# A graph kernel on one core: two of the next node tile's edge blocks placed between the products of the node step

## The chip, the cores and the metric

The kernel runs on one core of one Trainium2 chip. The metric is device time in microseconds (us) of one execution. Three runs of the kernel before gave 3855.67, 3860.93 and 3863.43 us; the median is 3860.93 us.

## The reference

Two graph layers over 6,250 nodes (256 features) and 100,000 edges sorted by destination. Cut to what matters:

```python
# layer 0, for every edge e and self edge of a node
e   = relu(ea @ ee_w1 + ee_b1) @ ee_w2 + ee_b2      # 64 -> 256 -> 256
agg = segment_sum(x[src] + e, dst)
h   = (1 + eps) * x + agg
h   = relu(ln(h @ w1 + b1) * g1 + be1)              # 256 -> 1024
h   = relu(ln(h @ w2 + b2) * g2 + be2)              # 1024 -> 1024
y   = h @ w3 + b3                                   # 1024 -> 256
x1  = ln(x + relu(ln(x + y) * bn_g + bn_b))
# layer 1: attention of 4 heads over the same edges
Wh  = x1 @ W.T
out = ln(x1 + elu(segment_softmax_sum(Wh, att, src, dst)))
```

## The kernel before, in words

**Stages.** A first stage reads x, splits it into a high and a low part (`x_parts` in HBM), and makes a plan: for each of the 49 node tiles (128 nodes) the first edge tile (128 edges) and the number of blocks of `BLOCK` = 4 edge tiles that touch it. Then `edges_and_nodes` computes layer 0 and the table for layer 1; this is the stage that the change edits. `attention` and `output_norm` follow and stay as they are.

**Blocks.** Edges are sorted by destination and destinations crowd at low node numbers. By the input's own indices the 49 node tiles take 29, 12, 10, 8, 7, 7, 6, 6 blocks, then five tiles take 5, twelve take 4, twenty-three take 3 and the last takes 2: 229 blocks in all. A block has two pairs of edge tiles. For each pair q, ScalarE rounds the edge attributes (`high`), VectorE takes the rest (`low`), TensorE makes the hidden layer in four matmuls (`hidden`), ScalarE and VectorE split its relu into two parts (`relu`, `hid_rest`), VectorE makes the one-hot matrix of destinations (`hit`, from `rel`), and TensorE adds rows and hidden parts into `ps_sum` in eight matmuls (`add_up`). Work runs one pair ahead: the block body is `hidden(1)`, `add_up(0)`, `hidden(2)`, `add_up(1)`, and the ScalarE part of block n reads the edge attributes of block n+1, so it waits for block n+1 to have landed.

**Rows and lists.** For each block SyncE loads the source indices and the edge attributes, GpSimd (POOL) issues four indirect gathers of 128 rows of 2 KB, and SyncE relays the landing with one semaphore (`landed`, line 638). There are `SLOTS` = 8 slots. SyncE loads block n+`LOOK` (`LOOK` = 5) when block n has landed and when block n+LOOK-SLOTS = n-3 has been added up (`free`).

**Order.** Every engine runs its own instruction list in order, written by hand. `pipeline` runs `body(i)` for i = 0 to 52. `body(i)` starts with a loop over all blocks of node tile i (`blocks(i)`), opened by a matmul into `ps_sum` (line 736) and closed by another (line 746). Behind it stands the node step: the products and transposes of tiles i-1 (w1), i-2 (w2), i-3 (w3) and i-4 (the table), interleaved. TensorE's part ends with the w3 product, then the next tile's opening matmul stands. VectorE and ScalarE have nothing of the blocks in the step.

**Start.** SyncE issues the weight loads (lines 374 to 380) right behind the last write of `x_parts`, and only then waits for these writes to land. TensorE waits for all weights and for the attention columns of `gat_w` before the first block loop.

## Time and profile before

| what | value |
|---|---|
| median of three runs | 3860.93 us |
| the profiled execution | 3850.51 us |
| its span (first to last instruction) | 3845.7 us |
| PE busy | 3076.2 us (80%) |
| DVE busy | 2377.1 us (62%) |
| ACT busy | 1838.8 us (48%) |
| POOL busy | 1942.2 us (51%) |
| mean granted TensorE clock | 0.946 |

The profiled execution is 10.4 us below the median. PE is TensorE, DVE is VectorE, ACT is ScalarE, POOL is GpSimd, SP is SyncE. The 40 slices of the page show PE at 8 to 9 tenths up to slice 25 and at 7 tenths from slice 27 on, where the attention stage runs. Slices 3 to 6, where POOL and the DMA engines are busiest, are those of the node tiles with many blocks.

### The profile page before, as it was taken

Reading aid. Unit: us, or ns where it says so; the run is one execution under the profiler, and the core shown is the slowest. Engines: PE = TensorE matmul, PEld = TensorE weight load, DVE = VectorE, ACT = ScalarE, POOL = GpSimd, SP = SyncE. Lnnn points to the kernel's source line nnn. Section 1 sums busy time; section 2 is a strip of 40 time slices with the busy share of each in tenths; the row PEclk is TensorE's granted clock in tenths of the full one; section 3 lists DMA queues with packets and bytes.
Section 4 is the critical chain, followed back from the end, with each engine's and each line's share of the span. In section 5 each row is a group of like instructions: output and inputs, shape, how many; then the busy total and the mean of one; then the engine's idle time right before and its main releaser. Section 6 shows DMA issues by size and latency. Waiting matters only on the chain. (4 is left out here: it accounts for less than half of the span.)

```text
span 3845.7 us, 78729 instructions
## 1 busy us (share of the span) xinstructions
PE 3076.2 (80%) x15284; PEld 2202.7 (57%) x15285; DVE 2377.1 (62%) x7407; ACT 1838.8 (48%) x5752; POOL 1942.2 (51%) x1961
## 2 busy tenths in 40 slices
PE   0678899999999999999999999377777777777760
PEld 0566666666666656656565665266666566665640
DVE  5555555555555554545555454577777777787766
ACT  1334444444444444444444444266666666666653
POOL 2777544443433332322323230377777777777762
PEclk9999999999999999999999999699989998999975
DMA  9999766665554453544435352233333333333333
GB/s 301 257 260 259 195 166 165 149 149 148 147 131 124 128 141 99 128 114 107 124 101 131 98 122 54 69 102 103 103 103 104 102 103 103 103 104 104 104 103 115
DMA packets 357240, 511.77 MB, mean 133 GB/s; under 512 B 106582, under 2 KB 172892, under 8 KB 357212
## 3 DMA queue, kind: packets, MB, share of 16 engines
q0 software_dynamic: 182592, 376.43, 39.0%
q1 hardware_dynamic: 146396, 109.24, 10.9%
q10 hardware_dynamic: 28224, 25.80, 2.2%
q14 instruction: 20, 0.16, 0.0%
q8 instruction: 8, 0.13, 0.0%
HBM read 477.22 MB, written 34.05 MB: 133 GB/s over the span
## 5 line engine op out<-in xcount | busy, mean ns | idle before, releaser
L675 POOL DMA_INDIRECT xg<-x_parts,idx x948 | 915.5, 966 | 1364.4 <-DMA idx<-in_srcT 1102.6
L1262 POOL DMA_INDIRECT sums<-wh_table,gidx x960 | 971.0, 1012 | 308.0 <-issue 286.6
L759 PE MATMUL ps_w<-w2s,arena 128*128 128x512 f32 x1568 | 711.4, 597 | 37.4 <-ACT arena L893 37.4
L1410 PE MATMUL ps_att<-sums,hits_r 128*128 128x260 f32 x1870 | 532.2, 420 | 0.0
L724 PE MATMUL ps_sum<-xg,edge_hits 128*128 x1832 | 417.5, 310 | 114.2 <-DVE edge_hits L1028 112.0
L1304 ACT ACTIVATE sums<-sums 128x64 f32<-128x64 f32 x1880 | 487.9, 337 | 6.1
L759 PEld LDWEIGHTS ps_w<-w2s,arena 128*128 128x128 f32 x1568 | 286.9, 190 | 343.6 <-issue 283.8
L874 ACT ACTIVATE hid_high<-ps_hid 128x512 fp32r<-128x512 f32 x459 | 272.9, 594 | 380.3 <-PE ps_hid L709 378.8
L1020 DVE SCALAR_TENSOR_TENSOR hid_low<-ps_hid,hid_high 128x512 fp32r<-128x512 f32 x459 | 316.0, 688 | 179.3 <-ACT hid_high L874 167.5
L1410 PEld LDWEIGHTS ps_att<-sums,hits_r 128*128 128x128 f32 x1870 | 369.2, 214 | 46.7
L724 PEld LDWEIGHTS ps_sum<-xg,edge_hits 128*128 128x128 f32 x1832 | 293.1, 191 | 171.0 <-issue 161.9
L707 PE MATMUL ps_hid<-ee_whl,ea_high 128*128 128x256 f32 x918 | 262.1, 307 | 153.1 <-DVE ea_low L1013 109.7
L1058 DVE TENSOR_TENSOR arena<-ps_w,b_all 128x512 f32<-128x512 f32 x196 | 135.5, 691 | 282.9 <-PE ps_n L751 203.1
L707 PEld LDWEIGHTS ps_hid<-ee_whl,ea_high 128*128 128x128 f32 x918 | 176.5, 192 | 200.0 <-issue 166.9
L869 ACT ACTIVATE ea_high<-ea 128x256 fp32r (+1 forms) x460 | 189.9, 413 | 174.8 <-SPq L638 125.6
L727 PE MATMUL ps_sum<-hid_low,edge_hits 128*128 128x256 f32 x916 | 260.1, 284 | 0.0
L726 PE MATMUL ps_sum<-hid_high,edge_hits 128*128 128x256 f32 x916 | 260.1, 284 | 0.0
L709 PE MATMUL ps_hid<-ee_whb,ea_low 128*128 128x256 f32 x918 | 240.5, 284 | 0.0
L1013 DVE TENSOR_TENSOR ea_low<-ea,ea_high 64x256 fp32r<-64x256 f32 x460 | 189.0, 411 | 74.8 <-ACT ea_high L869 70.5
L901 ACT ACTIVATE arena<-arena,powers 128x1 f32<-128x1 f32 x196 | 52.7, 291 | 358.7 <-DVE arena L1067 337.4
L1028 DVE TENSOR_TENSOR edge_hits<-iota_row,edge_rel 128x256 fp32r<-128x256 f32 x458 | 191.8, 419 | 28.1
L1128 DVE COPY score_dst<-ps_x 128x4 f32 (+1 forms) x49 | 7.9, 162 | 321.6 <-ACT arena L970 321.6
(209 smaller groups left out, 5504.8 us busy)
## 6 DMA issues: line engine op xcount, KB each, us to landing
ea<-in_eaT SPq DMA_DIRECT2D x474, 128.0 KB
sums<-wh_table,gidx POOLq DMA_INDIRECT x960
xg<-x_parts,idx POOLq DMA_INDIRECT x948
arena<-in_x ACTq DMA_DIRECT2D x98, 128.0 KB, 2.0
wh_table<-arena ACTq DMA_DIRECT2D x49, 130.0 KB, 1.9
staged<-in_x SPq DMA_DIRECT2D x7, 896.0 KB, 11.4
x_parts<-x_high SPq DMA_DIRECT2D x7, 896.0 KB, 9.0
x_parts<-x_low SPq DMA_DIRECT2D x7, 896.0 KB, 8.5
```

The lines of the kernel that those rows point to most:

```text
L675: g.indirect_dma_start(xg[:, BLOCK * u + k, :], None, e["x_parts"].bitcast(F32R), bass.IndirectOffsetOnAxis(ap=idx[u][:, k:k + 1], axis=0) ...
L707: t_.matmul(ps_hid[q % 2][:, k, :], ea_high[:, q % 2, tile], e["ee_whl"][:, :], start=True, stop=False)
L709: mm = t_.matmul(ps_hid[q % 2][:, k, :], ea_low[:, q % 2, tile], e["ee_whb"][:, :], start=False, stop=True)
L724: t_.matmul(ps_sum[:, 0:D], hits, row[:, part * D:(part + 1) * D], start=False, stop=False)
L726: t_.matmul(ps_sum[:, D:], hits, hid_high[:, q, k, :], start=False, stop=False)
L727: mm = t_.matmul(ps_sum[:, D:], hits, hid_low[:, q, k, :], start=False, stop=False)
L759: mm = t_.matmul(to, rowsT[:, k, :], weights[:, k, :], start=(k == 0), stop=(k == n - 1))
L874: a.activation(hid_high[:, q % 2, :, :] if SPLIT_HID else hid[:, q % 2, :, :], ps_hid[q % 2][:, :, :], ACT.Relu).then_inc(hid_set, 1)
L1020: v.scalar_tensor_tensor(hid_low[:, q % 2, :, :], ps_hid[q % 2][:, :, :], 0.0, hid_high[:, q % 2, :, :].bitcast(F32), ALU.max, ALU.subtrac ...
L1262: g.indirect_dma_start(rows_by_slot[:, GROUP * u + k, :], None, e["table"], bass.IndirectOffsetOnAxis(ap=idx[u][:, k:k + 1], axis=0)).then ...
L1304: ins = a.activation(row[:, 0:C], row[:, 0:C], ACT.Copy, scale=row[:, C:GROW])
L1410: mm = t.matmul(ps_sum[p % 2][:, :, :], hits[:, at, :], whg[:, at, :, :], start=(k == 0), stop=(k == GROUP - 1))
```

## The change

Two of each node tile's blocks leave the block loop. They are issued inside the node step of the tile before (`follows(i)`), pair by pair between the products, on PE, ACT and DVE. The loop runs the remaining blocks (`Fori(AHEAD_BLOCKS, count)`); the plan gives each tile at least three blocks, so the last tile takes 3 instead of 2. The first tile's two ahead blocks run before the pipeline, ahead of PE's wait for the weights. `SLOTS` becomes 4 and `LOOK` 3: block n+3 is loaded when block n has landed and block n-1 has been added up. The weight loads are issued once the writes of `x_parts` have landed; the two rows of attention weights are loaded into a piece of the node step's own buffers at the start of the stage. The opening and closing matmuls read 128 rows of two tensors instead of 32 rows of one. On DVE the sum `h_set` stands ahead of the statistics of `a1`; on ACT some square roots and DMA issues change places.

```diff
-SLOTS = 8
-LOOK = 5
+SLOTS = 4
+LOOK = 3
+AHEAD_BLOCKS = 2
@@ Pairs
     def loop(self, i):
         self.eng.reg_load(self.left, self.plan[0:1, COUNT_ROW[BLOCK], bass.ds(i, 1)])
-        return self.eng.Fori(0, self.eng.snap(self.left, min_val=1, max_val=EDGE_TILES))
+        return self.eng.Fori(AHEAD_BLOCKS, self.eng.snap(self.left, min_val=AHEAD_BLOCKS + 1, max_val=EDGE_TILES))
@@ first stage, SyncE
-                sp.wait_ge(loaded, 16 * 9)
+                for q in range(2):
+                    sp.wait_ge(high_out[q], 16 * len(range(q, BATCHES, 2)))
+                    sp.wait_ge(low_out[q], 16 * len(range(q, BATCHES, 2)))
+                sp.wait_ge(loaded, 16 * 7)
                 for to, of in [(ee_w2s, ee_w2), (w1s, w1), (w2s, w2), (w3s, w3), (gat_w, gat_wT)]:
...
-                for q in range(2):
-                    sp.wait_ge(high_out[q], 16 * len(range(q, BATCHES, 2)))
-                    sp.wait_ge(low_out[q], 16 * len(range(q, BATCHES, 2)))
@@ first stage, plan
+                    if size == BLOCK:
+                        chain.step(v.tensor_scalar(plan[0:1, row, 0:NODE_TILES], plan[0:1, row, 0:NODE_TILES],
+                                                   AHEAD_BLOCKS + 1, None, ALU.max))
@@ edges_and_nodes
+        def follows(i):
+
+            return not isinstance(i, int) or i + 1 < NODE_TILES
@@ SyncE
+            for to, of in zip(att_rows, (e["att_src"], e["att_dst"])):
+                sp.dma_start(to, of.rearrange("(o n) -> o n", o=1).to_broadcast([P, D])).then_inc(att_in, 16)
@@ TensorE
-            def blocks(i):
-                if past(i):
-                    pe.wait_ge(h0_used, i)
-                    pe.wait_ge(edge_set, i)
-                t_.matmul(ps_sum[:, :], e["ones_r"][0:32, :], e["self_parts"][0:32, :], start=True, stop=False)
-                with pairs.loop(i):
+            def pair(q):
+                if q == 0:
                     pairs.begin(range(0, 4))
-                    hidden(1)
-                    add_up(0)
-                    hidden(2)
-                    add_up(1)
+                hidden(q + 1)
+                add_up(q)
+                if q == UNIT - 1:
                     pe.reg_add(at_slot, at_slot, BLOCK)
                     pe.reg_mod(at_slot, at_slot, SLOTS * BLOCK)
                     pairs.end()
-                t_.matmul(ps_sum[:, :], e["ones_r"][32:64, :], e["self_parts"][32:64, :], start=False,
+
+            def begin_node(n):
+                if past(n):
+                    pe.wait_ge(h0_used, n)
+                    pe.wait_ge(edge_set, n)
+                t_.matmul(ps_sum[:, :], e["ones_r"][:, :], e["self_high"][:, :], start=True, stop=False)
+
+            def last_blocks(i):
+                with pairs.loop(i):
+                    pair(0)
+                    pair(1)
+                t_.matmul(ps_sum[:, :], e["ones_r"][:, :], e["self_low"][:, :], start=False,
                           stop=True).then_inc(sum_closed, 1)
@@ TensorE, body
                     turn_half(a1, 1).then_inc(a1_t[1], 1)
+                if follows(i):
+                    begin_node(i + 1)
+                    pair(0)
                 if runs(i, 0):
                     pe.wait_ge(edge_c, i + 1)
...
                     product(ps_w[0], a1T, e["w2s"][:, :, half(0)], range(KH), KH).then_inc(a2_mm[0], 1)
+                if follows(i):
+                    pair(1)
...
                     turn_half(a2, 1).then_inc(a2_t[1], 1)
+                if follows(i):
+                    pair(0)
                 if runs(i, 2):
                     product(ps_w[1], a1T, e["w2s"][:, :, half(1)], range(3, 6), KH)
...
                     product(ps_w[1], a1T, e["w2s"][:, :, half(1)], range(6, 8), KH).then_inc(a2_mm[1], 1)
+                if follows(i):
+                    pair(1)
@@ ScalarE, body
                     copied(edge_sumT, ps_e[:, 0, :]).then_inc(edge_c, 1)
+                if follows(i):
+                    slot = begin_block()
+                    high(2, slot)
...
                     scaled(a1T, 1, e["g1s"], e["be1s"]).then_inc(a1_c[1], 1)
...
+                if follows(i):
+                    relu(1)
...
                     scaled(a2T, 0, e["g2s"], e["be2s"]).then_inc(a2_c[0], 1)
+                if follows(i):
+                    slot = begin_block()
+                    high(2, slot)
@@ VectorE, body
+                if follows(i):
+                    first_tile(i + 1)
+                    slot = begin_block(i + 1)
...
                     leave(i - 2, not past(i, 2), 0, a2_mm, e["b2_all"], a2, a2_t, a2_out)
+                if follows(i):
+                    hid_rest(2)
+                    end_block()
+                    slot = begin_block(i + 1)
+                    low(2, slot)
+                    hid_rest(1)
+                    hit(1)
+                    low(3, slot)
...
                     leave(i - 2, not past(i, 2), 1, a2_mm, e["b2_all"], a2, a2_t, a2_out)
+                if follows(i):
+                    hid_rest(2)
+                    end_block()
```

TensorE's list of the node step, from the first half's transposes of `a1` on, in the kernel before (`ps_n` takes the transposes, `ps_e` the edge product, `ps_w` the wide products):

```order
L751 MATMUL ps_n<-ident,arena 128x128 x4
L751 MATMUL ps_e<-ident,arena 128x128 x2
L759 MATMUL ps_w<-w1s,arena 128x512 x4
L751 MATMUL ps_n<-ident,arena 128x128 x4
L759 MATMUL ps_e<-ee_w2s,arena 128x256 x2
L759 MATMUL ps_w<-w2s,arena 128x512 x8
```

And in the changed kernel, from the second half's transposes on (line 758 is the opening matmul of the next tile, 719 and 721 are `hidden`, 735 is the first of `add_up`):

```order
L769 MATMUL ps_n<-ident,arena 128x128 x4
L758 MATMUL ps_sum<-self_high,ones_r 128x512
L214 ISA
L719 MATMUL ps_hid<-ee_whl,ea_high 128x256
L721 MATMUL ps_hid<-ee_whb,ea_low 128x256
L719 MATMUL ps_hid<-ee_whl,ea_high 128x256
L721 MATMUL ps_hid<-ee_whb,ea_low 128x256
L218 REGISTER_ALU
L731 ISA
L735 MATMUL ps_sum<-xg,edge_hits 128x256
```

The opening matmul and the first pair of the next tile now stand between these transposes and the edge product; three more pairs follow further down.

VectorE's list around the bias sum of the first half of `a2` (line 1058), in the kernel before:

```order
L1058 TENSOR_TENSOR arena<-ps_w,b_all 128x512
L1128 ISA
L1128 COPY score_dst<-ps_x 128x4
L1058 TENSOR_TENSOR arena<-ps_w,b_all 128x512
L1064 BN_STATS arena<-arena 128x6 x2
```

And in the changed kernel, where line 1125 is that sum (here the names carry their buffers' numbers):

```order
L1125 TENSOR_TENSOR arena1<-ps_w0,b2_all 128x512
L1079 SCALAR_TENSOR_TENSOR hid_low<-ps_hid0,hid_high 128x512
L1107 ISA
L1109 REGISTER_ALU
L224 ISA
L1100 ISA
L1100 TENSOR_TENSOR edge_rel<-dst_cols,node_base 128x4
L218 REGISTER_ALU x2
L1087 TENSOR_TENSOR edge_hits<-iota_row,edge_rel 128x256
```

The rest of one block and the start of the next stand behind the sum, ahead of the second sum of the same tile.

## Rows read from the trace of the kernel before

**Rows 1.** Windows: us, busy of PE, PEld, DVE, ACT, POOL (instructions), granted clock, DMA share, GB/s

```profile
200.00:400.00 200.00, 160.67 (x908) 127.00 (x908) 113.81 (x271) 75.14 (x161) 150.55 (x157) 0.95 1.07 257
...
2000.00:2200.00 200.00, 186.72 (x815) 120.52 (x814) 102.69 (x285) 87.29 (x205) 57.70 (x60) 1.00 0.44 112
```

**Rows 2.** Timeline of PE, one trip of three blocks: start, us, operation, [idle before]

```profile
1983.53 0.50 PE L746 MATMUL ps_sum<-self_parts,ones_r 32*128 32x512 f32 x1
...
1990.56 7.13 PE L759 MATMUL ps_w<-w2s,arena 128*128 128x512 f32 x16 [0.73 <-ACT arena L893]
...
2010.57 0.39 PE L707 MATMUL ps_hid<-ee_whl,ea_high 128*128 128x256 f32 x1
...
2012.15 0.54 PE L724 MATMUL ps_sum<-xg,edge_hits 128*128 x2 [0.84 <-DVE edge_hits L1028]
...
2015.05 0.36 PE L707 MATMUL ps_hid<-ee_whl,ea_high 128*128 128x256 f32 x1
...
2016.15 0.55 PE L724 MATMUL ps_sum<-xg,edge_hits 128*128 x2 [0.38 <-DVE edge_hits L1028]
...
2017.24 0.28 PE L707 MATMUL ps_hid<-ee_whl,ea_high 128*128 128x256 f32 x1
...
2018.61 0.28 PE L727 MATMUL ps_sum<-hid_low,edge_hits 128*128 128x256 f32 x1
2019.01 0.36 PE L707 MATMUL ps_hid<-ee_whl,ea_high 128*128 128x256 f32 x1
...
2022.78 0.50 PE L746 MATMUL ps_sum<-self_parts,ones_r 32*128 32x512 f32 x1
```

**Rows 3.** Timeline of DVE, second half of the same step and the loop's entry

```profile
2005.77 0.16 DVE L1128 COPY score_dst<-ps_x 128x4 f32 x1 [6.69 <-ACT arena L970]
...
2011.27 0.16 DVE L1040 TENSOR_TENSOR edge_rel<-dst_cols,node_base 128x4 f32 x1 [1.61 <-issue]
```

**Rows 4.** Groups of the page: the longest part of a pair on ACT and on DVE

```profile
L874 ACT ACTIVATE hid_high<-ps_hid 128x512 fp32r<-128x512 f32 x459 | 272.9, 594 | 380.3 <-PE ps_hid L709 378.8
L1020 DVE SCALAR_TENSOR_TENSOR hid_low<-ps_hid,hid_high 128x512 fp32r<-128x512 f32 x459 | 316.0, 688 | 179.3 <-ACT hid_high L874 167.5
```

**Rows 5.** Timeline of ACT in the same step

```profile
1989.01 1.50 ACT L893 ACTIVATE arena<-ps_n,be1s,g1s 128x128 f32<-128x128 f32 x4 [2.02 <-PE ps_n L751]
```

**Rows 6.** Groups of POOL, 120 to 250 us: count, busy us, mean ns, idle before

```profile
L675 POOL DMA_INDIRECT xg<-x_parts,idx x103 | 100.2, 973 | 31.4 <-issue 28.4 <-DMA idx<-in_srcT 3.0
```

**Rows 7.** Line 638, SyncE's relay of a landed block, 116 to 300 us

```profile
L638 SPq EVENT_SEMAPHORE  x36: 27/28/28, 118.2 to 295.6; - x36
```

**Rows 8.** Timelines of POOL, ACT, SP and PE around the landing of one block

```profile
137.61 1.14 POOL L675 DMA_INDIRECT xg<-x_parts,idx  x1 [0.30 <-issue]
...
143.28 0.42 ACT L869 ACTIVATE ea_high<-ea 128x256 fp32r x1 [2.86 <-SPq L638]
...
143.37 0.34 SPq L628 DMA_DIRECT2D idx<-in_srcT  x1
...
146.47 0.28 PE L727 MATMUL ps_sum<-hid_low,edge_hits 128*128 128x256 f32 x1
...
146.73 0.94 POOL L675 DMA_INDIRECT xg<-x_parts,idx  x1 [0.30 <-DMA idx<-in_srcT]
```

**Rows 9.** Timelines of SP and POOL where the gathers had stopped

```profile
401.84 0.34 SPq L628 DMA_DIRECT2D idx<-in_srcT  x1
...
404.35 0.94 POOL L675 DMA_INDIRECT xg<-x_parts,idx  x1 [6.22 <-DMA idx<-in_srcT]
```

**Rows 10.** DMA issues of the page: KB each, median us to landing

```profile
x_parts<-x_low SPq DMA_DIRECT2D x7, 896.0 KB, 8.5
```

**Rows 11.** Timeline of PE: the closing matmuls of tiles 0, 3 and 48

```profile
258.61 0.50 PE L746 MATMUL ps_sum<-self_parts,ones_r 32*128 32x512 f32 x1
...
429.15 0.50 PE L746 MATMUL ps_sum<-self_parts,ones_r 32*128 32x512 f32 x1
...
2332.71 0.49 PE L746 MATMUL ps_sum<-self_parts,ones_r 32*128 32x512 f32 x1
```

More of the change, by code:

```diff
@@ L722, in add_up @@
                     row = xg[:, bass.ds(slot + (UNIT * q + k), 1), :].rearrange("p o d -> p (o d)")
-                    for part in range(2):
-                        t_.matmul(ps_sum[:, 0:D], hits, row[:, part * D:(part + 1) * D], start=False, stop=False)
+                    t_.matmul(ps_sum[:, 0:D], hits, row[:, 0:D], start=False, stop=False)
+                    t_.matmul(ps_sum[:, 0:D], hits, row[:, D:], start=False, stop=False)
                     if SPLIT_HID:
@@ L846, in _ @@
             hidden(0)
+            begin_node(0)
+            for _ in range(AHEAD_BLOCKS):
+                pair(0)
+                pair(1)
             pe.wait_ge(weights_in, 16 * e["WEIGHTS"])
@@ L875, in relu, with begin_block, end_block, whole_block @@
                              ACT.Relu).then_inc(hid_set, 1)
-            def blocks(i):
-                with pairs.loop(i):
-                    pairs.begin(range(0, 5))
-                    slot = bass.ds(act.snap(ahead, min_val=0, max_val=SLOTS - 1), 1)
-                    high(2, slot)
-                    relu(1)
-                    high(3, slot)
-                    relu(2)
-                    act.reg_add(ahead, ahead, 1)
-                    act.reg_mod(ahead, ahead, SLOTS)
-                    pairs.end()
+            def begin_block():
+                pairs.begin(range(0, 5))
+                return bass.ds(act.snap(ahead, min_val=0, max_val=SLOTS - 1), 1)
+            def end_block():
+                act.reg_add(ahead, ahead, 1)
+                act.reg_mod(ahead, ahead, SLOTS)
+                pairs.end()
+            def whole_block():
+                slot = begin_block()
+                high(2, slot)
+                relu(1)
+                high(3, slot)
+                relu(2)
+                end_block()
             def scaled(to, n, scale, shift):
@@ L910, in body @@
                     act.dma_start(xa, rows(e["x"], i)).then_inc(xa_in, 16)
-                    blocks(i)
+                    with pairs.loop(i):
+                        whole_block()
                     if past(i):
@@ L939, in body @@
                 if runs(i, 1):
+                    act.wait_ge(a1_var, i)
+                    root(mv1).then_inc(a1_std, 1)
+                if follows(i):
+                    high(3, slot)
+                if runs(i, 1):
                     act.wait_ge(a1_set, i)
                     normed(a1, mv1).then_inc(a1_n, 1)
+                if follows(i):
+                    relu(2)
+                    end_block()
                 if runs(i, 0):
@@ L963, in body @@
                     scaled(a2T, 1, e["g2s"], e["be2s"]).then_inc(a2_c[1], 1)
+                if runs(i, 4):
+                    t = i - 4
+                    act.wait_ge(x1_set, t + 1)
+                    act.dma_start(rows(e["x1_dram"], t), x1).then_inc(x1_stored, 16)
+                if follows(i):
+                    relu(1)
+                    high(3, slot)
                 if runs(i, 4):
@@ L991, in _ @@
             relu(0)
+            for _ in range(AHEAD_BLOCKS):
+                whole_block()
             act.wait_ge(weights_in, 16 * e["WEIGHTS"])
@@ L1081, in body @@
                 if runs(i, 0):
-                    blocks(i)
+                    with pairs.loop(i):
+                        whole_block(i)
                     dve.wait_ge(xa_in, (i + 1) * 16)
@@ L1096, in body @@
                 if runs(i, 1):
-                    for n in range(2):
-                        leave(i - 1, not past(i, 1), n, a1_mm, e["b1_all"], a1, a1_t, a1_out)
+                    leave(i - 1, not past(i, 1), 0, a1_mm, e["b1_all"], a1, a1_t, a1_out)
+                if follows(i):
+                    low(2, slot)
+                if runs(i, 1):
+                    leave(i - 1, not past(i, 1), 1, a1_mm, e["b1_all"], a1, a1_t, a1_out)
+                if follows(i):
+                    hid_rest(1)
+                    hit(1)
                 if runs(i, 4):
```

124 lines of the change are left out of this document (71 added, 53 removed).

## The prediction

> **What bounds the kernel now.** I read the windows first. From about 400 to 2330 us TensorE is busy 187 of 200 us at full granted clock, with POOL at 58 and the DMA share at 0.44 [rows 1]: TensorE bounds this stage, and what counts is where it stands still. From 120 to 400 us the DMA share is 1.07 and POOL is busy 151 of 200 us [rows 1]: there the gathers bound. The attention stage (2450 us on) has no instruction of the change; I leave it at its time.
>
> The timeline of one trip of a tile with three blocks comes next [rows 2]. A trip is 2022.78 - 1983.53 = 39.25 us. The node step, with the next tile's opening, takes 1983.53 to 2010.57 = 27.04 us; the three blocks take 12.21 us. Inside the step TensorE stands once, 0.73 us, for ScalarE. Inside the blocks it stands in each one: a block starts every 2019.01 - 2015.05 = 3.96 us, but its second pair is 2017.24 to 2018.73 = 1.49 us of matmuls (the last one starts at 2018.61 and the next could start 0.12 us later), and the first pair is at most 2.19 - 0.38 = 1.81 us. I take 1.57 us for a pair, 3.14 us for a block; the other 0.82 us is waiting for the one-hot matrix and the loop's own branch. The first block of a loop is worse, 2010.57 to 2015.05 = 4.48 us, as VectorE enters its loop late (1.61 us idle with nothing to wait for [rows 3]).
>
> **The steady trips.** Two blocks leave the loop (2 x 3.96 = 7.92 us) and come back as four pairs in the step (6.28 us); the loop's first-block wait stays, as one block is left there. The 0.73 us wait goes: the first pair and the opening matmul now stand ahead of it, and ScalarE's scaling, 1989.01 to 1990.51 [rows 5], then ends before TensorE asks. With its ramp that wait is about 0.85 us. So a trip changes by -7.92 + 6.28 - 0.85 = -2.5 us, to 36.75 us.
>
> This holds if ScalarE and VectorE bring each pair's parts in time. I laid the new lists out by hand from the closing matmul (0) on, each operation at its mean of the page; the longest parts of a pair are 0.59 us on ScalarE and 0.69 us on VectorE [rows 4]. VectorE: first one-hot matrix done at 3.1 us, needed at 6.2. `low` and `hid_rest` of the first pair done at 8.3, needed by the second pair at about 16. The edge sum `h_set` at 12, needed at 17. The bias sum of `a2` waits for the transposes at 17.3, behind it `hid_rest` and the second block's one-hot matrix, done at 19.5, needed at 21. Last `hid_rest` at 23.6, needed at 27.8. ScalarE: `a2T`'s first half done at 19.0, needed at 20.1. The tight places have about 1 us each. VectorE has the room: in the second half of the step it is idle 6.69 us in one wait [rows 3]. What queues behind a late pair is the whole rest of the step on that engine, so a wait there is paid by TensorE once the 1 us is used up. The added register load on VectorE's sequencer, the 128 rows of the opening matmul (512 columns as before) and the changed order of `h_set` I cost at nothing; the same room hides them, and without it they would cost some 0.3 us a trip.
>
> 35 tiles of three and four blocks (tiles 13 to 47): 35 x -2.5 = -88 us. Five tiles of five blocks: their third loop block asks for rows whose slot came free only 3.5 us ahead of the loop, which just fits; 5 x -2.4 = -12 us. The last tile gets a third block: 36.75 against 26.6 + 8.7 = 35.3, +1.4 us.
>
> **The room for four blocks.** Before, a block's load starts as soon as the block five ahead of it lands. Gathers come at (100.2 + 31.4)/103 x 4 = 5.11 us a block [rows 6], and landings agree: (295.6 - 118.2)/35 = 5.07 us [rows 7]. Now block n+3 is loaded when n has landed and n-1 is added up. From the landing of one block [rows 8]: a block's last gather ends at 138.75, the block is seen at 143.28, 4.5 us later (I take 4, as other landings come sooner); the block before it is added up at 146.59, 3.3 us on, because its last pair waits for the next block's attributes; a list issued at 143.37 releases POOL at 146.7, 3.3 us (2.5 us where the queue is idle, 401.84 to 404.35 [rows 9]). So POOL may start block n+3 at 4 + 3.3 + 0.3 + 3.3 = 10.9 us after it ended block n, while it is busy with two others for 10.2 us. The period becomes (5.1 + 10.9)/3 = 5.35 us instead of 5.11. Below: 4 us may be 3, then nothing is lost. Above: under a full queue a landing took 8.5 us [rows 10]; with that in place of 4 the period is 6.85 us.
>
> Tiles 0 to 3 hold 59 blocks, closed at 429.15 before [rows 11]: 59 x 0.24 = +14 us. Their node steps used to be bridged by eight landed blocks; with four, POOL runs dry in the steps of tiles 1 and 2, and I add +6 us. The start moves little: SyncE waits for the last `x_parts` write before the weights (a queue idle for some 2 us) and issues two small loads ahead of the first list (0.45 us each): +3.5 us on the first gather. The first two blocks ahead of the weights wait only for gathers.
>
> Tiles 4 to 7 (7, 7, 6, 6 blocks) become ring-bound at the end of their loops. The slot of the first loop block is free at 4.3 us, its successor lands at 4.3 + 0.3 + 2.5 + 4.9 + 3.5 = 15.5 us, and the fourth loop block asks at 12.8: 2.7 us of wait, some 2 more for a fifth. With 2.5 us saved and these paid, tiles of six come out even and tiles of seven lose 2.2 us each: +4.4 us.
>
> **The sum.** +3.5 + 14 + 6 + 4.4 - 12 - 88 + 1.4 = -71 us, against the profiled execution's 3850.5: 3780 us. The median shown lies 10.4 us higher, so I predict 3790 us for a median, 0.982 of before. This likeliest case by itself runs from 3765 to 3815 us.
>
> One rule speaks to the size of the ring. The row shows 4.5 us from the end of a gather's issue to the landing seen [rows 8]. The Trainium skill (DMA: Bandwidth & Descriptors, section Anatomy of one DMA, SWDGE path) gives 2.0 us plus the bytes at 436 GB/s for one transfer, an estimate of 2.6 us for these 256 KB. By that rule the ring would keep up with POOL and the +14 us would be nothing; the row is slower, with the queue full, and I go by the row.
>
> **Rivals.**
> 1. Better: the ring costs nothing and the first-block wait shrinks. For it: POOL's and the ring's 10.2 and 10.9 us are nearly equal; VectorE loads one register fewer at the loop's entry (part of the 1.61 us in rows 3). Against it: the one-hot matrix is still made after the entry. Pairs at the 1.49 us of rows 2 and 0.5 us off the entry give -3.3 us a trip, 40 x -0.8 = -32, and -20 from the ring: 3738 us.
> 2. Worse in the step: the two in-order lists deliver late. For it: margins of about 1 us; relu, scale and root share ScalarE, and every wait passes on. Against it: half-idle engines [rows 3]. At 0.5 us for each of four pairs a trip saves only 0.5 us: 40 x 2 = +80, 3870 us. At 0.2 us a pair, 3822 us. It decides against the change from 0.45 us a pair on.
> 3. Slower by the ring: four slots starve the gathers. Its place is the start to 430 us and the ends of loops of five blocks or more. At the 6.85 us of the upper bound: 59 x 1.5 = +88 more, and 2.9 us more in each of tiles 4 to 12, +26: 3904 us. It decides from a period of about 6.5 us on. Against it: fewer gathers in flight make the queue shorter, and 8.5 us was for 896 KB writes.
> 4. The change does not do what it says: the pairs in the step move the wait from the loop to the step's end and a trip stays at 39.25 us. Then only the ring and the start remain, +28 us: 3889 us.
>
> **How the numbers follow.** Forecast 0.52 (3765 to 3815); rival 1 0.22 (3720 to 3765); rival 2 0.15, of which two thirds stay below the time before; rival 3 0.07, rival 4 0.04. The range that leaves out about 2 in 10 is 3740 to 3845. Below 3853 us, faster by over 0.2% (about what a measurement here can tell from no change): 0.52 + 0.22 + 0.10 + 0.03 of rival 3's weak form = 0.87. Of the 0.13 left, 0.03 lies within 0.2% and 0.10 is slower.
>
> **What would show each step.** Trips of three blocks, closing matmul to closing matmul, at 36.75 us instead of 39.25, with no idle at the w2 product. In the step four pairs of about 1.5 us; rival 2 shows as idle of TensorE ahead of lines of `add_up` or of the transposes there. Line 638's relay in the first 250 us every 5.35 us (5.1: rival 1; over 6: rival 3), and the closing of tile 3 at about 453 us instead of 429. ScalarE waiting for the relay in tiles of six and seven blocks. The closing of tile 48 at about 2262 us instead of 2332.71 [rows 11]. I am wrong if the stage after 2450 us, unchanged in code, changes its length by more than a few us, or if the steady trip is not within 1 us of 36.75.

## The result, and the profile after

The changed kernel takes 3932.65 us (median of 4 runs, 3927.19 to 3937.97) against 3859.11 us (4 runs of the kernel before, 3855.67 to 3863.43). The ratio is 1.019 (95% interval 1.0172 to 1.0208): slower by 1.9%, where 3790 us and a gain of 1.8% were forecast, outside the range of 3740 to 3845. The profiled execution took 3937.97 us, its span is 3936.1 us, 90.4 us more than the span of the kernel before.

The windows of the changed kernel, for the two stretches of [rows 1] (busy us of PE, PEld, DVE, ACT, POOL, then granted clock, DMA share, GB/s):

```profile
200.00:400.00 200.00, 134.82 (x703) 118.32 (x704) 87.84 (x207) 54.56 (x122) 111.78 (x117) 0.80 0.81 194
2000.00:2200.00 200.00, 193.44 (x900) 131.42 (x899) 116.10 (x327) 95.15 (x225) 65.20 (x68) 1.00 0.49 125
```

The second stretch is better than before: 193 of 200 us of TensorE are busy. The first is worse on every engine, and also on the DMA (0.81 against 1.07): nothing is at its limit there, so something waits for something in turn. The closing matmuls of tiles 0, 3 and 48 in the timeline of PE, which answer to [rows 11]:

```profile
312.68 0.39 PE L764 MATMUL ps_sum<-self_low,ones_r 128*128 128x512 f32 x1
...
538.25 0.51 PE L764 MATMUL ps_sum<-self_low,ones_r 128*128 128x512 f32 x1
...
2397.10 0.40 PE L764 MATMUL ps_sum<-self_low,ones_r 128*128 128x512 f32 x1
```

So tile 3 closes 109.1 us later than before (forecast +24). The loss still grows to 153.6 us at tile 12 (closed at 1029.90 us, before at 876.29); only from there on does the change catch up, and tile 48 is 64.4 us late. One trip of three blocks, closing to closing, beside [rows 2]:

```profile
2076.73 0.40 PE L764 MATMUL ps_sum<-self_low,ones_r 128*128 128x512 f32 x1
...
2083.57 1.02 PE L777 MATMUL ps_e<-ee_w2s,arena 128*128 128x256 f32 x4
2084.43 7.03 PE L777 MATMUL ps_w<-w2s,arena 128*128 128x512 f32 x16
2107.89 0.47 PE L719 MATMUL ps_hid<-ee_whl,ea_high 128*128 128x256 f32 x1
...
2109.45 0.38 PE L735 MATMUL ps_sum<-xg,edge_hits 128*128 x1 [0.73 <-DVE edge_hits L1087]
...
2112.34 0.40 PE L764 MATMUL ps_sum<-self_low,ones_r 128*128 128x512 f32 x1
```

It takes 2112.34 - 2076.73 = 35.61 us, not 39.25 and not the 36.75 of the forecast. The idle ahead of the w2 product is gone; the one-hot matrix of the loop's first block is what TensorE still waits for (0.73 us).

The group of SyncE's report of a landed block (line 648 now), from 118 to 300 us; then ScalarE's group that waits for it and the gathers, both from the page (of ScalarE busy us, mean ns, idle before it, released by; of the gathers count and median us from issue to landing):

```profile
L648 SPq EVENT_SEMAPHORE  x26: 27/28/28, 122.8 to 295.5; - x26
```

```profile
L900 ACT ACTIVATE ea_high<-ea 128x256 fp32r (+1 forms) x462 | 192.1, 416 | 481.1 <-SPq L648 462.7
```

```profile
xg<-x_parts,idx POOLq DMA_INDIRECT x940, 3.7
```

26 reports in 172.7 us are one every 172.7/25 = 6.91 us, against 5.07 [rows 7] and the 5.35 of the forecast. Over the kernel ScalarE waits 462.7 us for this report; before it was 125.6.

**Why 6.9 us.** One round of it, from the timelines of POOL, ACT, PE and SP of the changed kernel:

```profile
178.07 0.94 POOL L687 DMA_INDIRECT xg<-x_parts,idx  x1 [0.30 <-issue]
179.22 0.42 ACT L900 ACTIVATE ea_high<-ea 128x256 fp32r x1 [3.72 <-SPq L648]
183.11 0.41 PE L739 MATMUL ps_sum<-hid_low,edge_hits 128*128 128x256 f32 x1
183.88 0.34 SPq L638 DMA_DIRECT2D idx<-in_srcT  x1
184.42 1.14 SPq L640 DMA_DIRECT2D ea<-in_eaT  x2
186.32 0.42 ACT L900 ACTIVATE ea_high<-ea 128x256 fp32r x1 [4.10 <-SPq L648]
187.45 0.94 POOL L687 DMA_INDIRECT xg<-x_parts,idx  x1 [2.59 <-DMA idx<-in_srcT]
```

Call the block reported at 179.22 n. SyncE's list is: report n, wait until n-1 is added up, load n+3, report n+1. The report of n lets ScalarE make `ea_high`, without which the last pair of block n-1 can't be added up; that is done at 183.11 + 0.41 = 183.52. Only then is SyncE's wait over; it issues the load, 183.88 to 185.56, and then comes to the report of n+1, which releases ScalarE at 186.32. The last gather of n+1 was issued from 178.07 to 179.01, 7.3 us before that release. With the median of 3.7 us from issue to landing it was in at about 181.8 us, so the report came some 4 us after its rows (an estimate from these two rows). The round is 4.3 + 0.4 + 2.4 = 7.1 us, and no transfer of rows stands in it: the report of n+1 waits until n-1 is added up, and that waits for the report of n. POOL, at the end of it, runs dry for 2.59 us here, as its next list was issued so late.

### The profile page after: what moved, and what is told of

Read it like the earlier page. It is cut to its first block and busy times, and to the rows that moved or that the text cites. A ratio compares the mean times of both kernels' runs of the same rounds, so it can differ in the third digit from the quotient of the medians.

```text
span 3936.1 us, 78537 instructions
## 1 busy us (share of the span) xinstructions
PE 3080.1 (78%) x15308; PEld 2280.3 (58%) x15309; DVE 2373.2 (60%) x7414; ACT 1822.8 (46%) x5756; POOL 1935.8 (49%) x1953
## 5 line engine op out<-in xcount | busy, mean ns | idle before, releaser
L687 POOL DMA_INDIRECT xg<-x_parts,idx x940 | 900.5, 958 | 1541.1 <-DMA idx<-in_srcT 1317.0
L719 PE MATMUL ps_hid<-ee_whl,ea_high 128*128 128x256 f32 x922 | 326.1, 372 | 300.0 <-ACT ea_high L900 181.5
L900 ACT ACTIVATE ea_high<-ea 128x256 fp32r (+1 forms) x462 | 192.1, 416 | 481.1 <-SPq L648 462.7
L719 PEld LDWEIGHTS ps_hid<-ee_whl,ea_high 128*128 128x128 f32 x922 | 195.0, 212 | 349.5 <-ACT ea_high L900 200.0
L735 PE MATMUL ps_sum<-xg,edge_hits 128*128 x920 | 304.9, 331 | 65.4 <-DVE edge_hits L1087 55.6
L736 PE MATMUL ps_sum<-xg,edge_hits 128*128 x920 | 280.9, 305 | 0.0
L739 PE MATMUL ps_sum<-hid_low,edge_hits 128*128 128x256 f32 x920 | 279.3, 304 | 0.0
L738 PE MATMUL ps_sum<-hid_high,edge_hits 128*128 128x256 f32 x920 | 278.6, 303 | 0.0
L721 PE MATMUL ps_hid<-ee_whb,ea_low 128*128 128x256 f32 x922 | 261.3, 302 | 0.0
L735 PEld LDWEIGHTS ps_sum<-xg,edge_hits 128*128 128x128 f32 x920 | 191.9, 209 | 107.2 <-issue 105.2
L721 PEld LDWEIGHTS ps_hid<-ee_whb,ea_low 128*128 128x128 f32 x922 | 196.2, 213 | 25.6 <-issue 22.2
```

Of the source, the lines that this page charges most:

```text
L687: g.indirect_dma_start(xg[:, BLOCK * u + k, :], None, e["x_parts"].bitcast(F32R), bass.IndirectOffsetOnAxis(ap=idx[u][:, k:k + 1], axis=0) ...
L719: t_.matmul(ps_hid[q % 2][:, k, :], ea_high[:, q % 2, tile], e["ee_whl"][:, :], start=True, stop=False)
L721: mm = t_.matmul(ps_hid[q % 2][:, k, :], ea_low[:, q % 2, tile], e["ee_whb"][:, :], start=False, stop=True)
L735: t_.matmul(ps_sum[:, 0:D], hits, row[:, 0:D], start=False, stop=False)
L736: t_.matmul(ps_sum[:, 0:D], hits, row[:, D:], start=False, stop=False)
L738: t_.matmul(ps_sum[:, D:], hits, hid_high[:, q, k, :], start=False, stop=False)
```

## The experiments

Ratios are to the kernel before, run beside each experiment on the same chip. Its median was between 3852.82 and 3859.94 us in the five groups of runs, so a difference of two medians from different groups is good to about 7 us; lengths of stretches are from the profiled executions.

### The old ring under the new step

```diff
-SLOTS = 4
-LOOK = 3
+SLOTS = 8
+LOOK = 5
```

(with the plan's shift from slots to rounds, 2, back at 3). Eight slots fit into SBUF beside the rest of the change.

> The changed kernel with the old ring: eight slots and gathers five blocks ahead, everything else of the change kept. Theory A (the ring of four, through SyncE's order, cost the 150 us of the first 1000 us; the step merged with two blocks gains on every trip): the closing of tile 3 comes back to 429 us within 10 us, tile 12 to 876 or a little less, trips of three blocks stay at 35.6 us, SyncE is done before the stage ends so that the barrier follows the last product within 5 us; the whole takes about 3740 us, 3720 to 3770. Rival B (the merged step itself is what slowed the tiles of five and more blocks, by its order of waits): trips of five blocks stay near 50 us and of seven near 60, and the whole stays above 3820 us.

3698.68 us, ratio 0.960 (0.9584 to 0.9616). Its report group and closings of tiles 3, 39, 40 and 48:

```profile
L648 SPq EVENT_SEMAPHORE  x36: 27/28/28, 119.5 to 297.3; - x36
```

```profile
425.99 0.40 PE L764 MATMUL ps_sum<-self_low,ones_r 128*128 128x512 f32 x1
...
1848.04 0.40 PE L764 MATMUL ps_sum<-self_low,ones_r 128*128 128x512 f32 x1
...
1883.64 0.40 PE L764 MATMUL ps_sum<-self_low,ones_r 128*128 128x512 f32 x1
...
2168.37 0.40 PE L764 MATMUL ps_sum<-self_low,ones_r 128*128 128x512 f32 x1
```

The period is back at (297.3 - 119.5)/35 = 5.08 us, and tile 3 closes 3 us ahead of before. Every trip, of three to seven blocks, is 3.6 to 4.0 us shorter than before (tiles 4 to 47: 1706.8 against 1868.3 us, 44 x 3.67), so the step merged with two blocks costs the long tiles nothing. The time is 21 us below theory A's range, which had not given the long tiles the full gain. Rival B is out. The ring of four costs 3932.65 - 3698.68 = 234 us by the medians (243 us by the profiled spans).

### The report ahead of the wait

```diff
                 for u in range(SLOTS):
-                    relay(u)
+                    relay((u + 1) % SLOTS)
                     free()
                     load(u + LOOK)
```

(one report ahead of the loop, and its counts raised one block earlier; still four slots).

> Four slots as in the changed kernel; SyncE reports block n+1 as landed before it waits for the slot of block n-1 and issues load n+3, no longer behind both. Theory A (the report stands behind the wait and the load, 4.6 + 2.5 us, though the packets are long in): the period of tiles 0 to 3 falls from 7.0 to 5.0-5.6 us per block, the closing of tile 3 from 538 to 430-470, and the whole to about 3810 us (3780 to 3840). Rival C (four slots are too few for the gathers' own latency, whoever reports it): the period stays at 6.5 us or more and the whole within 20 us of 3933.

3806.66 us, ratio 0.9876 (0.986 to 0.9893): another order of the same instructions gives back 126 of the 234 us, as theory A had it, and the kernel with four slots is 1.2% faster than the one before. By the profiled spans it is 132 us: 39 up to tile 3, 22 in tiles 4 to 7, 35 in tiles 8 to 12 and 38 in the tiles behind them, less 2 after the last. From tile 8 on its trips are those of eight slots, to 0.2 us (43.5 us for five blocks). But the period is (298.0 - 118.3)/28 = 6.42 us, not the 5.0 to 5.6 of theory A, and tile 3 closes at 498.90 us. Its report group, and one block from load to report (timelines of SP, POOL and ACT):

```profile
L648 SPq EVENT_SEMAPHORE  x29: 27/28/28, 118.3 to 298.0; - x29
```

```profile
188.82 0.34 SPq L638 DMA_DIRECT2D idx<-in_srcT  x1
...
192.63 0.94 POOL L689 DMA_INDIRECT xg<-x_parts,idx  x1 [0.68 <-issue]
...
196.36 1.03 POOL L689 DMA_INDIRECT xg<-x_parts,idx  x1 [0.30 <-issue]
...
201.58 0.42 ACT L902 ACTIVATE ea_high<-ea 128x256 fp32r x1 [3.56 <-SPq L648]
```

Now the load of n+3 stands behind the report of n+1, so it is two reports ahead, not three. From load to its block's report are 201.58 - 188.82 = 12.8 us; over two that is 6.4 us, the period measured. Rival C's latency is there, spread over two periods; that the list's order and not the number of slots makes it two is read from the list, and no run tries four slots with the load issued earlier. From the last gather's end to the report seen are 201.58 - 197.39 = 4.2 us, near the 4.5 of [rows 8] and the 4 that the prediction took. The estimate of 2.6 us there, worked out from what the Trainium skill states (DMA: Bandwidth & Descriptors, section Anatomy of one DMA, SWDGE path), is not what these traces show: this report, and the 3.7 us of the changed kernel's page, stay above it, and neither figure decided.

### The ring alone

The kernel before with `SLOTS = 4`, `LOOK = 3` and the shift of 2, nothing else.

> The kernel before with the ring of the changed one and nothing else: four slots, gathers three ahead. Theory A (a report can be only one block ahead of what has been added up, and comes 2.5 us behind it): tiles 0 to 3 take 7.0 us per block as in the changed kernel (closing of tile 3 at 530-550), and the bursts of three blocks also get longer, by about 3 us for the second and third block each, so that trips of three blocks take 44-46 us; the whole 4150 to 4350 us. Rival D (the ring only costs where gathers set the pace, in tiles 0 to 3 or so): trips of three blocks stay at 39.2 us and the whole is about 3970 us.

4445.27 us, ratio 1.1509 (1.1456 to 1.1562), above theory A's range. Closings of two tiles of three blocks, and ScalarE's last two waits for the report in the loop of that trip:

```profile
2535.88 0.79 PE L746 MATMUL ps_sum<-self_parts,ones_r 32*128 32x512 f32 x1
...
2584.16 0.61 PE L746 MATMUL ps_sum<-self_parts,ones_r 32*128 32x512 f32 x1
```

```profile
2572.08 0.42 ACT L869 ACTIVATE ea_high<-ea 128x256 fp32r x1 [3.54 <-SPq L638]
...
2579.93 0.42 ACT L869 ACTIVATE ea_high<-ea 128x256 fp32r x1 [5.35 <-SPq L638]
```

Tile 3 closes at 546.34, near the 538.25 of the changed kernel, and rival D falls: trips of three blocks take 45 to 48 us (theory A had 44 to 46), 6 to 9 more than before. The loop asks for reports 3.96 us apart [rows 2], and here they come 7.85 us apart. In the changed kernel two of the blocks lie in the step and begin at 2082.15 and 2096.52, the third at 2107.89; over 11 us apart the reports have time, and the same ring costs nothing in a trip of three. The merged step thus hid most of what the ring costs (234 against 592 us).

### The surplus loads at the end

```diff
                     product(ps_x[:, 0:D], a2T, e["w3s"], range(KH), KH).then_inc(y_mm, 1)
+                if isinstance(i, int) and i == NODE_TILES - 1:
+                    pe.sem_inc(sum_mm, SLOTS * UNIT)
...
             pipeline(pe, body)
-            pe.sem_inc(sum_mm, SLOTS * UNIT)
```

> The changed kernel, but TensorE lets SyncE's last surplus loads go at the end of the step in which the last node tile was closed, not after the last step. Theory A (the surplus loads and gathers wait for TensorE's last count and hold the barrier after the stage for 13 us): SyncE's last load comes 60 us or more before the barrier, the barrier follows TensorE's last product within 5 us instead of 17, and the whole is 13 us (8 to 16) shorter than the changed kernel, about 3920. Rival E (the barrier is held by something else, a store or the exchange of semaphores): barrier still 15-17 us behind the last product, no change.

TensorE's closing count is given as soon as the last tile's step is done, not after the last step. 3918.91 us, ratio 1.0167 (1.015 to 1.0184): 13.7 us less than the changed kernel by the medians. The changed kernel's last load and last gather of the stage, TensorE's last product and the first gather of the next stage; then the same of this one:

```profile
2495.70 2.13 PE L777 MATMUL ps_x<-gat_w,arena 128*128 128x264 f32 x4 [0.47 <-ACT arena L934]
...
2496.10 0.34 SPq L638 DMA_DIRECT2D idx<-in_srcT  x1
...
2502.37 0.94 POOL L687 DMA_INDIRECT xg<-x_parts,idx  x1 [0.30 <-issue]
...
2543.53 1.19 POOL L1357 DMA_INDIRECT sums<-wh_table,gidx  x1 [15.28 <-DMA sums<-run_breaks]
```

```profile
2416.09 0.34 SPq L638 DMA_DIRECT2D idx<-in_srcT  x1
...
2492.06 2.13 PE L777 MATMUL ps_x<-gat_w,arena 128*128 128x264 f32 x4 [0.47 <-ACT arena L935]
...
2527.36 1.19 POOL L1358 DMA_INDIRECT sums<-wh_table,gidx  x1 [15.36 <-DMA sums<-run_breaks]
```

From the start of the last product to the first gather of the next stage are 47.8 us in the one, 35.3 in the other (35.7 in the kernel before). Blocks are loaded in whole rounds of the ring, so some surplus ones come last (232 blocks for 230). With four slots SyncE waits, for the last of them, for a block that never comes, and gets on only with TensorE's closing count, at 2496. The stretch is 12.5 us shorter without that wait; theory A holds.

### One block in the step instead of two

Eight slots; the second pair(0) and pair(1) of the step and their parts on ScalarE and VectorE are left in the loop (`AHEAD_BLOCKS = 1`).

> Eight slots and the changed step, but only one block (two pairs, the ones ahead of the e_mm product and behind the first w2 product) is taken into the step; two or more stay in the loop. Theory A (what a block in the step saves is its waits in the loop, 3.96 - 2.85 = 1.1 us, and the stand ahead of the first w2 product with its slow ramp, 1.4 us, goes with the first pair): trips of three blocks take 36.7 us against 35.6 with two blocks and 39.23 before; the whole is about 50 us above the eight-slot version, 3735 to 3760. Rival B (each block brings the same 1.8 us, the stand is not the first pair's): trips of 37.4 us, the whole 3765 to 3790.

3762.13 us, ratio 0.9751 (0.9732 to 0.977).

```profile
1909.22 0.39 PE L764 MATMUL ps_sum<-self_low,ones_r 128*128 128x512 f32 x1
...
1937.52 0.47 PE L719 MATMUL ps_hid<-ee_whl,ea_high 128*128 128x256 f32 x1
...
1946.45 0.40 PE L764 MATMUL ps_sum<-self_low,ones_r 128*128 128x512 f32 x1
```

A trip is 37.23 us: 2.0 us from the first block, 1.6 from the second. The time lies just above theory A's range and below rival B's, the trip nearer to rival B. The parts say more. With 1.42 us a pair, the step without its pairs is 28.30 - 2.84 = 25.5 us here, and 31.16 - 5.68 = 25.5 with two blocks, against 27.04 before: the stand goes wholly with the first pair, as theory A says. But the loop keeps 8.93 us for two blocks, where 12.21 us were for three, so the first block taken out saves only 3.28 us there, less than the 3.96 us of a block. The loop's first block has become longer: 5.25 us (1937.52 to 1942.77), against 4.48 before [rows 2] and 4.45 with two blocks in the step. Why is open.

### Three attempts at the loop's first block

The one-hot matrix of the loop's first pair made in the step (e6), then also its `ea_high` and `ea_low` (e9), then also the normalising of a2 moved out of the way into the next step (e12), all with eight slots. In all three the engines concerned no longer enter their loop for a tile of three blocks: a branch leads around it and the one block left stands behind it. The core of the first, on VectorE:

```diff
                     hid_rest(2)
                     end_block()
+                    place_block(i + 1)
                 if runs(i, 2):
                     spread(i - 2, a2, st2, mv2, a2_out, a2_var)
```

> Eight slots, two blocks in the step; VectorE also makes the one-hot matrix of the loop's first pair in the step, before the statistics of a2, and no longer after it has entered its loop. Theory A (the wait of 0.73 us for this matrix is what the first loop block has over the others): the wait goes, the next one, for ea_low of the following pair, is about 0.6 us shorter than the old and its ramp, so trips of three blocks take 34.8 to 35.2 us and the whole 3665 to 3685. Rival B (ScalarE and VectorE are both late there, the wait only moves): trips stay at 35.6 us and the whole within 8 us of 3699.

> As the one-hot version, and ScalarE also makes ea_high, VectorE ea_low, of the loop's first block in the step, ahead of the normalising of a2. Theory A (what made the one-hot version slower is ea_high, which stands on ScalarE behind the 1.25 us normalising, and that in turn behind VectorE's statistics, now 0.6 us later): TensorE's 1.17 us wait for ea_high in the loop goes, the loop block takes 3.3 to 3.9 us against 5.1 there and 4.45 with eight slots, trips of three blocks 34.5 to 35.3 us, the whole 3640 to 3690. Rival B (the later statistics of a2 hurt the next step, whoever makes ea_high): trips stay above 36.5 us and the whole above 3725.

> As the run e9, but ScalarE normalises a2 (1.25 us) in the next step, where it is idle for 3.9 us behind the first pair's relu, and no longer between the step and the loop; the root for it stays. Theory A (the wait only moved in e6 and e9, because in the in-order list the relu of the loop's pair stands behind this normalising, which itself waits for VectorE's statistics; TensorE's 2.23 us wait for the second one-hot matrix is that): the wait goes, TensorE stands less than 0.5 us in the loop block, trips of three blocks take 34.2 to 35.0 us, the whole 3635 to 3675, below the eight-slot version's 3699. Rival B (something else in the step has become late): trips stay at or above 35.6 us and the whole above 3695.

3751.71, 3763.74 and 3702.17 us; ratios 0.9728 (0.9712 to 0.9744), 0.9764 (0.9748 to 0.978) and 0.9592 (0.9576 to 0.9608). e6 comes out slower than either of its theories had it, and in e9 and e12 rival B's numbers came. None is faster than eight slots as they are (e12's ratio is the same within the intervals, its trips are 0.3 us longer); each removed its wait and got another. TensorE's wait in its last block, in e6 and in e9; and for e12 the same with ScalarE's rows ahead of it:

```profile
1926.36 0.36 PE L720 MATMUL ps_hid<-ee_whl,ea_high 128*128 128x256 f32 x1 [1.17 <-ACT ea_high L901]
```

```profile
2018.40 0.39 PE L736 MATMUL ps_sum<-xg,edge_hits 128*128 x1 [2.23 <-DVE edge_hits L1105]
```

```profile
1928.35 0.29 ACT L948 ACTIVATE arena<-arena,powers 128x1 f32<-128x1 f32 x1 [2.12 <-DVE arena L1171]
1928.86 0.35 ACTq L957 DMA_DIRECT2D arena<-in_x  x1
1930.03 0.60 ACT L906 ACTIVATE hid_high<-ps_hid 128x512 fp32r<-128x512 f32 x1 [1.38 <-PE ps_sum L740]
...
1931.91 0.38 PE L736 MATMUL ps_sum<-xg,edge_hits 128*128 x1 [1.43 <-DVE edge_hits L1106]
```

In e6 `ea_high` stands behind the normalising of a2, which stands behind VectorE's later statistics; in e9 the relu takes its place in that queue. The waits are only a part of it, as one trip of e6 and one of the eight-slot version show (columns as in [rows 1]):

```profile
1891.13:1928.51 37.38, 35.86 (x161) 24.36 (x161) 20.39 (x57) 16.67 (x40) 11.58 (x13) 0.96 0.47 120
...
1848.04:1883.64 35.60, 34.52 (x162) 23.48 (x161) 20.34 (x58) 16.67 (x40) 12.02 (x13) 1.00 0.49 130
```

With the same work TensorE is busy for 1.34 us more in e6, at a granted clock of 0.96 instead of 1.00: most of the 1.78 us that its trip is longer. In three trips of e9 the clock is 0.95 to 0.98, in e12 it is 1.00 again. With the normalising away (e12) the wait for the pair's second one-hot matrix is still 1.43 us. The profile names line 740 for the relu, but what it needs, the pair's hidden products, ended by 1929.05. Between the root (ended 1928.64) and the relu ScalarE's sequencer issues a DMA (0.35 us), loads the block count (0.28 us) and branches around its loop, 1.4 us in all; VectorE then waits for this relu. That these steps between the node step and the loop's block are the floor is read from the trace, not tried. Trips of three take 37.2, 37.5 and 35.9 us on average.

### Six slots

`SLOTS = 6`, `LOOK = 4`, rounds by a multiplication and a shift.

> Six slots, gathers four ahead, all else as changed; SyncE's wait for a slot then asks for block n-2, not n-1 (eight slots: n-3). Theory A (the loss of four slots is that this wait asks for a block that is added up only 4.6 us after the landing seen, which holds the next report; a block one earlier is already added up): period of tiles 0 to 3 at 5.1 to 5.4 us, closing of tile 3 at 426 to 445 us, and as 234 blocks are rounded up to, the surplus loads again wait for TensorE's last count, +10 to 13 us at the barrier: the whole 3705 to 3740. Rival C (it is the number of gathers in flight that counts, in proportion): tile 3 closes half-way, 470 to 490 us, and the whole is about 3800.

3717.17 us, ratio 0.9637 (0.9621 to 0.9653). The report group:

```profile
L649 SPq EVENT_SEMAPHORE  x36: 27/28/28, 118.1 to 295.7; - x36
```

The period is (295.7 - 118.1)/35 = 5.07 us and tile 3 closes at 426.12, as with eight: asking for one block earlier, SyncE's wait is no longer one. Rival C is out. This run has both one block more between the gather and the wait and one gather more ahead, so it doesn't say which of the two is enough. The 18.5 us above eight slots are surplus loads again (55.3 against 35.5 us from TensorE's last product to the next stage). They are more than the 10 to 13 expected; by the count of 234 blocks for 230 two loads are held there, not one.

### The weights later, and the attention stage

The kernel before with SyncE's waits for the last writes of `x_parts` ahead of the weights:

> The kernel before, with one edit: SyncE issues the loads of the weights after the last write of x_parts, not before it. Theory A (the start is bound by splitting x and the first gathers, the weights are not needed before 250 us): closing of tile 0 moves by +1 to +3 us, as in the eight-slot version (260.17 against 258.61), and the whole by the same. Rival D (the weights come out of the split's way and it ends sooner): tile 0 closes 2 us or more earlier. Theory A also has nothing that reaches the attention stage: from its first gather to the end 1378 to 1382 us as in the kernel before, not the 1391 of the kernels with the changed step.

3858.36 us, ratio 1.000 (0.9991 to 1.001); tile 0 closes at 259.08 (258.61 before), 0.5 us later: less than theory A's 1 to 3 us, and not earlier, as rival D had it. This edit costs nothing that can be measured.

The attention stage has no changed instruction, but from its first gather to the last instruction it takes 1392.6 us in the changed kernel and 1378.6 before; all kernels with the changed step have 1385 to 1397, the ring alone and the late weights 1381.7 and 1380.2. The gather's group there, of the changed kernel and of the late weights:

```profile
L1357 POOL DMA_INDIRECT sums<-wh_table,gidx x960 | 979.6, 1020 | 309.2 <-issue 287.4
```

```profile
L1262 POOL DMA_INDIRECT sums<-wh_table,gidx x960 | 971.8, 1012 | 309.1 <-issue 285.7 <-DMA sums<-run_breaks 23.0 <-DMA sums<-wh_table,gidx 0.3
```

The idle time is the same, the gathers' instructions are longer (7.8 us of the 12.4 between these two). One reason was tried, where the loops lie in the instruction memory: `head_slot={engine: 0}` on the five loops of the stage.

> The eight-slot version; in the attention stage the first instruction of each engine's loop is laid at the start of a fetch block, so that code ahead of it does not shift it. Theory A (the attention stage is 8 to 14 us longer in all kernels with the changed step because the longer code ahead shifts its loops): from the first gather of that stage to the end 1376 to 1382 us instead of 1390.6, and equal within 3 us to the kernel before laid in the same way. Rival E (something else of the change, not the placing): still 1387 or more, and 8 to 14 us above the kernel before so laid.

> The kernel before with the attention stage's loops laid at the start of a fetch block, as in the run ahead. Theory A: the stage takes the same time, within 3 us, as in the eight-slot version so laid (whichever time that is). Rival E: it stays at 1378 to 1382 us while the other stays 8 to 14 us above it.

3695.43 us, ratio 0.9588 (0.9572 to 0.9604), and 3861.49 us, ratio 1.0018 (1.0008 to 1.0027). The stage takes 1392.3 us in the first (1390.6 unplaced) and 1387.2 in the second (1378.6 unplaced). Theory A's 1376 to 1382 us came in neither. Placing alone moves the kernel before by 0.18%, so it can make a part of the difference; but 5.1 us stay between the two where theory A allows 3 and rival E wants 8 or more. What makes the rest is open.

## Why the prediction was wrong, step by step

By the closings, in profiled executions, change against before:

| stretch | forecast | measured | with eight slots |
|---|---|---|---|
| start and tiles 0 to 3 | +3.5 +14 +6 | +109.1 | -3.2 |
| tiles 4 to 7 | +4.4 | +28.1 | -15.1 |
| tiles 8 to 12 | -12 | +16.4 | -18.5 |
| tiles 13 to 47 | -88 | -89.5 | -127.8 |
| last tile | +1.4 | +0.3 | +0.3 |
| after its closing | 0 | +26.0 | +11.7 |
| sum | -71 | +90.4 | -152.6 |

**The step that failed is the period of the ring.** The prediction had the right wait (n-1 added up, 3.3 us after n's landing), but put it and the load's 3.3 us only on the way to POOL, and shared the sum over three blocks: (5.1 + 10.9)/3 = 5.33, taken as 5.35. It never asked what else stands behind that wait in SyncE's list. The next report does, and on it the wait and the issue of the load are paid for each block: 6.91 us. Against the 5.07 us before, that makes 59 x 1.84 = 109 us for the 59 blocks, about the whole delay of tile 3 (the period is measured within tile 0). The Trainium skill (Trainium Architecture — The Big Picture, section Inside one NeuronCore) says that each engine has its own instruction stream and that they meet only through semaphores. The trace agrees: the report came 7.3 us after the issue of the block's last gather had ended, where a report that nothing holds came 4.2 us after it (second experiment), as its giver stood at another semaphore and at the load. That holding the report costs time is shown by the second experiment (126 us back); with six slots and four gathers ahead the loss is gone but for the surplus loads. The rest of the 234 us, some 108, remains with the report first: the load is then only two reports ahead (12.8/2 = 6.4 us), and 12 us of it are the surplus loads.

**Rival 3 named the outcome but not the mechanism.** It had "slower by the ring" at 6.85 us and 3904 us, but from a slow landing (8.5 us), and gave it 0.07. A report that nothing holds came 4.2 us after the gather, so the price of its period was right by accident. It stays 29 us short (47 by the profiled spans, +43 against +90): it priced tiles 4 to 12 at +18 us, where +44 came, and put nothing behind the last tile, where +26 came.

**The bridging of steps, +6, and tiles 4 to 7, +4.4.** Both were sized as a shortage of rows. The ring costs the blocks of a loop 43 us in tiles 4 to 7, 35 in tiles 8 to 12, 33 in tiles 13 to 23 and 5 behind them (changed kernel against eight slots). With the report first, half of the 43 us remain and nothing from tile 8 on: there it was the held report alone, in tiles 4 to 7 also the shorter look ahead.

**The steady trip, -2.5, was too small; it is -3.65.** The trip was to be 27.04 - 0.85 + 6.28 for the step and 4.29 for the loop's block. Measured are 31.16 and 4.45. Four pairs cost 5.7, not 6.28: the 1.57 us a pair, read between 1.49 and 1.81 in the loop, still held waits, while in the step a pair is 12 matmuls at 0.118 us, 2082.15 to 2083.57 = 1.42. The rest of the step fell by 1.6, not 0.85: 0.89 for the stand (1.75 to 0.86 us from the product ahead to the w2 product), 0.28 for the w3 product, which a pair now follows directly (3.54 to 3.26), 0.3 for the closing and opening matmuls, which now read 128 rows instead of 32 (0.43 to 0.24 and 0.42 to 0.31 us to the next matmul); the prediction had costed the rows at nothing, and no run tries them by themselves. At 35.61 us the trip is 1.14 us from the forecast, more than the 1 us that the prediction allowed itself. Rival 2 (lists late) and rival 4 (a trip of 39.25) are out; rival 1's -3.3 a trip was near, its free ring was not.

**Tiles 13 to 47 agree by accident.** -88 was 35 x -2.5. Measured are 23 trips of three at -3.6 (-82) and 12 of four at -0.6 (-7), where the ring takes most of the 3.67 us.

**After the last tile, 0 was forecast, +26.0 came.** 12 are the surplus loads (47.8 against 35.7), shown by the fourth experiment: with `LOOK - SLOTS + 1` = 0 SyncE's last wait asks for a block that doesn't exist. The other 14 are the attention stage (1392.6 against 1378.6), which the prediction had named as a sign of being wrong; the placing of its loops can make a part of them, the rest is open.

**The start, +3.5,** was 0 to 2 (tile 0 closes at 259.08 with the weights' edit alone, at 260.17 with eight slots). The closing of tile 0 at 312.68 is the ring.

## What to carry to other kernels

When a wait gets tighter (asks for something later), list what stands behind it on its engine before pricing it, signals above all: a semaphore that others wait for must not queue behind a wait that they release. When a ring is made smaller, work out for each in-order queue how many blocks lie between what it waits for and what it gives next, and test the last, surplus blocks of the count. And a change of several edits is worth taking apart even when it loses: this one is 4% faster than the kernel before once the ring is left at eight slots, which fitted all along.

## What the runs showed of the hardware

TensorE's granted clock fell in some of the rounds in which it waited. Windows of the changed kernel, from `ea_high` to the block added up, in a round of 7.1 us and one of 6.25 (columns as in [rows 1]):

```profile
179.20:183.60 4.40, 3.21 (x14) 3.08 (x15) 2.90 (x7) 1.80 (x4) 2.96 (x3) 0.61 0.95 230
...
193.70:197.20 3.50, 1.92 (x12) 1.55 (x12) 2.54 (x6) 1.79 (x4) 1.87 (x2) 0.99 0.66 170
```

At 0.61 (mostly the 1.2 GHz level) the last matmul of the pair takes 0.41 us instead of 0.28, and from `ea_high` to the block added up are 4.3 us; at 0.99 (the 2.4 GHz level) it is 3.45 us, near the 3.3 of [rows 8], and the round takes 6.25 us. Of the mean period of 6.91 us some 0.7 us are thus the clock's, an estimate from these two rounds. TensorE had stood for 2.06 us ahead of its first matmul in the slow window and for 1.67 us in the fast one; why the clock fell for one and not for the other the rows don't show.

Laying the five loops of the attention stage at other places in the instruction memory, with no other edit, moved the stage by 8.6 us of 1379 and its gathers' mean time from 1012 to 1015 ns; the whole kernel moved by 0.18% (0.08 to 0.27).
